# Cross attention of one layer: the helpers' banks, the places of the maxima, and one more addition on GpSimd

## The edit

- The turn and the outputs leave the ring: they take their place in the rotation of the three scores banks. ScalarE, no longer VectorE, copies the turned rows.
- The ring holds maxima alone. They stand at listed tiles, each before or behind the value products due there.
- GpSimd adds the two halves of its sums at each head's end; the outputs then need one denominator product of each query block instead of two (three instead of four in the last head).
- The first turn moves behind the forming of values. VectorE waits for the bias at the first maximum, not ahead of the second split of the context; loads of queries, second leading rows and first keys are issued behind three context loads.

```diff
-    EVENTS, OUT_AT, TURN_AT = QUADS + 2, 2, 15
-    BEGUN = EVENTS - 1 - TURN_AT
+    BEFORE, BEHIND = 0, 1
+    MAXIMA_AT = [(1, BEFORE), (5, BEFORE), (8, BEHIND), (11, BEFORE), (14, BEHIND), (20, BEFORE), (23, BEHIND), (29, BEFORE),
+                 (32, BEHIND), (38, BEFORE), (41, BEFORE), (44, BEHIND), (50, BEFORE), (54, BEFORE), (57, BEFORE), (62, BEFORE)]
+    TURN_AT, OUT_AT = (53, BEHIND), (10, BEFORE)
+    BEGUN = sum(at > TURN_AT for at in MAXIMA_AT)
...
-    POOL_OPS = [len(on) - 1 for on in on_pool]
+    POOL_OPS = [len(on) for on in on_pool]
...
-    def events(n, tile):
-
-        for i in range(EVENTS):
-            if i * TILES // EVENTS == tile:
-                if i == OUT_AT:
-                    return [("out", n - 1, 0)] if n > 0 else []
-                if i == TURN_AT:
-                    return [("turn", n + 1, 0)] if n + 1 < XH else []
-                count = n * QUADS + QUADS + BEGUN + i - (i > OUT_AT) - (i > TURN_AT)
-                return [("max", count // QUADS, count % QUADS)] if count < XH * QUADS else []
-        return []
+    def maxima(n, at):
+
+        if at not in MAXIMA_AT:
+            return []
+        count = QUADS + n * QUADS + BEGUN + MAXIMA_AT.index(at)
+        return [divmod(count, QUADS)] if count < XH * QUADS else []
...
+    slots = [("turn", 0, 0)]
+    for n in range(XH):
+        for tile in range(TILES):
+            slots.append(("score", n, tile))
+            for place in (BEFORE, BEHIND):
+                if (tile, place) == OUT_AT and n > 0:
+                    slots.append(("out", n - 1, 0))
+                if (tile, place) == TURN_AT and n + 1 < XH:
+                    slots.append(("turn", n + 1, 0))
+    slots.append(("out", XH - 1, 0))
+    slot_of = {slot: i for i, slot in enumerate(slots)}
...
+        def slot_free(index):
+
+            kind, n, tile = slots[index]
+            return (s["p"], n * TILES + tile + 1) if kind == "score" else (s["row"] if kind == "turn" else s["given"], n + 1)
...
-            load_q(0)
-            load_q(1)
-            load_leading(1)
-            sp.dma_start(words(m["k"][3 * XD + 1:ROWS_K, 0]), scr["ones"][:, 0:QLEN]).then_inc(s["rows0"], 16)
-            load_k(0)
             for j in range(VT):
                 if j + 2 < VT:
                     sp.wait_ge(s["lo"], j + 1)
                     sp.dma_start(raw[:, j % 2], ins["ctx"][j + 2]).then_inc(raw_in[j % 2], 16)
+                if j == 2:
+                    load_q(0)
+                    load_q(1)
+                    load_leading(1)
+                    sp.dma_start(words(m["k"][3 * XD + 1:ROWS_K, 0]), scr["ones"][:, 0:QLEN]).then_inc(s["rows0"], 16)
+                    load_k(0)
...
-                if entry > 0:
-                    pe.wait_ge(s["ring_out"], entry)
...
+            def leading(n, idx):
+                c, qb = idx // QB, idx % QB
+                if idx == 0:
+                    pe.wait_ge(qm_in[n % 2], n // 2 * 64 + 64)
+                    pe.wait_ge(km_in[n % 2], n // 2 * 64 + 64)
+                if n * QUADS + idx > 0:
+                    pe.wait_ge(s["looked"], n * QUADS + idx)
+                for r in range(4):
+                    rows = slice(r * XD, (r + 1) * XD)
+                    last = nc.tensor.matmul(g["ps"][:, R + r, :], m["qm"][rows, n % 2, qb * P:(qb + 1) * P], m["km"][rows, n % 2, c, :],
+                                            start=True, stop=True)
+                last.then_inc(s["found"], 1)
+
+            def slot_bank(kind, n, tile=0):
+                index = slot_of[kind, n, tile]
+                if index >= SBANKS:
+                    pe.wait_ge(*slot_free(index - SBANKS))
+                return g["ps"][:, SCORES + index % SBANKS, :]
+
+            def turn(n):
+                pe.wait_ge(s["maxed"], n + 1)
+                out = slot_bank("turn", n)
+                for qb in range(QB):
+                    last = nc.tensor.matmul(out[3 * XD:ROWS_K, qb * P:(qb + 1) * P], m["row"][:, qb, :], g["ident"][:], start=True, stop=True)
+                last.then_inc(s["turned"], 1)
+
+            def outputs(n):
+                pe.wait_ge(s["out_read"], n + 1)
+                pe.wait_ge(s["sum_pool"], DONE_POOL[n + 1])
+                if n == XH - 1:
+                    pe.wait_ge(s["sum_dve"], len(on_vector) - 1)
+                out = slot_bank("out", n)
+                parts = [m["sums"][:, n % 2, 0:BANK]] + ([late_sums[:, 0:BANK], late_sums[:, BANK:2 * BANK]] if n == XH - 1 else [])
+                for qb in range(QB):
+                    at = slice(qb * P, (qb + 1) * P)
+                    nc.tensor.matmul(out[:, qb * P:qb * P + XD + 1], m["o"][:, at], g["fold"][:], start=True, stop=False)
+                    for i, part in enumerate(parts):
+                        last = nc.tensor.matmul(out[:, qb * P + XD:qb * P + XD + 1], part[:, at], m["ones"][:, 0:1],
+                                                start=False, stop=(i == len(parts) - 1))
+                last.then_inc(s["folded"], 1)
...
-                if count >= SBANKS:
-                    pe.wait_ge(s["p"], count - SBANKS + 1)
-                nc.tensor.matmul(g["ps"][:, SCORES + count % SBANKS, :], keys, m["q"][0:ROWS_K, n % 2, :], start=True, stop=True
+                nc.tensor.matmul(slot_bank("score", n, tile), keys, m["q"][0:ROWS_K, n % 2, :], start=True, stop=True
...
-                    for event in beside(j, t):
-                        through_ring(event)
+                    for head, idx in beside(j, t):
+                        leading(head, idx)
             pe.wait_ge(s["vout"], VT * NC4)
+            turn(0)
             for n in range(XH):
                 for tile in range(TILES):
                     scores(n, tile)
-                    due(n, tile)
-                    for event in events(n, tile):
-                        through_ring(event)
+                    for place in (BEFORE, BEHIND):
+                        if place == BEHIND:
+                            due(n, tile)
+                        for head, idx in maxima(n, (tile, place)):
+                            leading(head, idx)
+                        if (tile, place) == OUT_AT and n > 0:
+                            outputs(n - 1)
+                        if (tile, place) == TURN_AT and n + 1 < XH:
+                            turn(n + 1)
             for tile in range(LAG):
                 due(XH, tile)
-            for event in after:
-                through_ring(event)
+            outputs(XH - 1)
...
+            def take_row(n):
+                act.wait_ge(s["turned"], n + 1)
+                bank = SCORES + slot_of["turn", n, 0] % SBANKS
+                nc.scalar.copy(m["q"][3 * XD:ROWS_K, n % 2, :], g["ps"][3 * XD:ROWS_K, bank, :]).then_inc(s["row"], 1)
...
+            take_row(0)
...
+                    if tile == TURN_AT[0] and n + 1 < XH:
+                        take_row(n + 1)
...
-                    pool.wait_ge(s["ring_in"], entry_of["out", n - 2, 0] + 1)
+                    pool.wait_ge(s["folded"], n - 1)
...
+                pool.wait_ge(s["sum_pool"], DONE_POOL[n + 1] - 1)
+                nc.gpsimd.tensor_tensor(mine[:, 0:BANK], mine[:, 0:BANK], mine[:, BANK:2 * BANK], ALU.add).then_inc(s["sum_pool"], 1)
...
-                elif kind == "turn":
-                    nc.vector.tensor_copy(m["q"][3 * XD:ROWS_K, n % 2, :], g["ps"][3 * XD:ROWS_K, R, :]).then_inc(s["row"], 1)
-                    dve.wait_ge(s["row"], n + 1)
-                    dve.sem_inc(s["ring_out"], 1)
...
+            def give(n):
+                dve.wait_ge(s["folded"], n + 1)
+                out = g["ps"][:, SCORES + slot_of["out", n, 0] % SBANKS, :].rearrange("p (q c) -> p q c", q=QB)
+                nc.vector.reciprocal(m["den"][:, n % 2], out[:, :, XD]).then_inc(s["inv"], 1)
+                dve.wait_ge(s["inv"], n + 1)
+                nc.vector.tensor_tensor(g["o"][:, n], out[:, :, 0:XD], m["den"][:, n % 2].unsqueeze(2).to_broadcast([P, QB, XD]),
+                                        ALU.mult).then_inc(s["given"], 1)
...
-            dve.wait_ge(s["bias"], 16 * WIDE)
...
+                        if head == 0 and idx == 0:
+                            dve.wait_ge(s["bias"], 16 * WIDE)
+                        look(head, idx)
```

More of the change, by code:

```diff
@@ L365, in cross_attention @@
     LEAD, SPARE = 6, 4
-    def events(n, tile):
-        for i in range(EVENTS):
-            if i * TILES // EVENTS == tile:
-                if i == OUT_AT:
-                    return [("out", n - 1, 0)] if n > 0 else []
-                if i == TURN_AT:
-                    return [("turn", n + 1, 0)] if n + 1 < XH else []
-                count = n * QUADS + QUADS + BEGUN + i - (i > OUT_AT) - (i > TURN_AT)
-                return [("max", count // QUADS, count % QUADS)] if count < XH * QUADS else []
-        return []
-    before = [("max", 0, i) for i in range(QUADS)] + [("turn", 0, 0)] + [("max", 1, i) for i in range(BEGUN)]
+    def maxima(n, at):
```

(53 more changed lines are left out.)

## What the kernel has to compute

```python
qm = _split_heads(q @ Wq.T + bq)
km = _split_heads(k @ Wk.T + bk)
vm = _split_heads(v @ Wv.T + bv)
scores = jnp.einsum('bnlh,bnph->bnlp', qm, km) / np.sqrt(HEAD_DIM).astype(np.float32)
scores = jnp.where(mask, scores, MASK_FILL)
attn = jax.nn.softmax(scores, axis=-1)
out = jnp.einsum('bnlp,bnph->bnlh', attn, vm)
```

## Baseline

| | us |
|---|---|
| time, median of 3 runs (2012.83 to 2017.28) | 2017.05 |
| profiled execution, its own time | 2029.25 |
| its span on core 2, the slowest (all cores: 1991.2 to 2027.5) | 2027.5 |
| first to last scores matmul of the heads, on core 2 | 469.9 to 1416.5 |
| TensorE busy | 1822.1 (90%) |
| VectorE / ScalarE / GpSimd busy | 1209.4 / 983.5 / 815.7 |

### One profiled run, no edit

One profiled execution on the slowest core, in us unless ns is written; L12 is line 12 of the kernel. 1 busy time (PEld: TensorE's weight loads), 2 busy tenths in 40 slices (PEclk: granted clock), 3 DMA queues, 4 the chain that ended last, 5 costly groups with the idle time before them and its releaser, 6 DMA issues. The chain is left out here.

```text
span 2027.5 us, 24908 instructions; the slowest of 8 cores (1991.2 to 2027.5 us)
## 1 busy us (share of the span) xinstructions
PE 1822.1 (90%) x9398; PEld 1056.4 (52%) x9398; DVE 1209.4 (60%) x1318; ACT 983.5 (49%) x1549; POOL 815.7 (40%) x382
## 2 busy tenths in 40 slices
PE   4999689999999999999999999999797997289999
PEld 2887567774333333333333333333585766168887
DVE  3676423435667666666766666762545863767776
ACT  2333223235556555656655656657233542056665
POOL 0000000005778877878877777885003640000000
PEclk8999778889999999999999999999798997589999
DMA  5799884457543345444344454330253321339995
GB/s 174 226 291 282 251 213 142 159 156 177 116 98 82 79 103 110 98 98 87 82 107 99 101 111 89 80 97 1 99 192 110 109 78 46 141 117 336 332 333 200
DMA packets 171100, 294.18 MB, mean 145 GB/s; under 512 B 14114, under 2 KB 92578, under 8 KB 157602
## 3 DMA queue, kind: packets, MB, share of 16 engines
q1 hardware_dynamic: 170980, 292.58, 51.7%
HBM read 231.37 MB, written 61.16 MB: 144 GB/s over the span
## 5 line engine op out<-in xcount | busy, mean ns | idle before, releaser
L671 DVE CUSTOM_DVE_ANT_0 ps<-ps,xa_bias 128x2048 f32<-128x2048 f32 x256 | 588.7, 2300 | 312.5 <-PE ps L515 312.5
L658 POOL TENSOR_TENSOR xa_sums<-xa_p,xa_sums 128x1024 f32<-128x1024 f32 x294 | 698.3, 2375 | 142.1 <-ACT xa_p L639 118.7
L639 ACT ACTIVATE xa_p<-ps 128x512 f32<-128x512 f32 x1024 | 557.9, 597 | 375.4 <-PE ps L545 375.2
L545 PE MATMUL ps<-xa_q,xa_k 98*128 98x512 f32 x1024 | 395.3, 465 | 1.0 <-ACT xa_p L626 0.7
L561 PE MATMUL ps<-xa_p,xa_v 128*32 128x512 f32 x2048 | 388.0, 629 | 0.0
L563 PE MATMUL ps<-xa_p,xa_ones 128*32 128x512 f32 x704 | 383.5, 628 | 0.0
L545 PEld LDWEIGHTS ps<-xa_q,xa_k 98*128 98x128 f32 x1024 | 172.4, 195 | 303.3 <-ACT xa_p L639 230.3
L658 POOL TENSOR_TENSOR xa_sums<-xa_p 128x1024 f32<-128x1024 f32 x16 | 37.6, 2350 | 540.2 <-ACT xa_p L639 540.2
L515 PE MATMUL ps<-xa_km,xa_qm 32*128 32x512 f32 x1024 | 133.7, 511 | 48.6 <-DVE xa_mx L671 39.3
L582 PE MATMUL ps<-w_wv_hi,xa_k 128*128 128x512 f32 x512 | 146.7, 435 | 27.1 <-DVE xa_k L692 27.1
L1464 DVE TENSOR_TENSOR ex_w_lo<-m_parts,ex_w_hi 128x2048 fp32r<-128x2048 f32 x64 | 146.0, 2282 | 2.2 <-ACT ex_w_hi L1437 2.2
(11 more groups left out here) (201 smaller groups left out, 2311.9 us busy)
## 6 DMA issues: line engine op xcount, KB each, us to landing
m_parts<-in_w_gate_up SPq DMA_DIRECT2D x64, 1024.0 KB, 6.8
xa_k<-scr_k SPq DMA_DIRECT2D x192, 256.0 KB
c_raw<-in_ctx SPq DMA_DIRECT2D x32, 1024.0 KB, 10.1
xa_km<-scr_k SPq DMA_DIRECT2D x64, 256.0 KB, 5.7
scr_v<-xa_p SPq DMA_DIRECT2D x16, 1024.0 KB, 5.7
xa_v<-scr_v SPq DMA_DIRECT2D x32, 512.0 KB, 8.9
scr_k<-proj_khi SPq DMA_DIRECT2D x15, 1024.0 KB, 10.6
scr_k<-proj_klo SPq DMA_DIRECT2D x15, 1024.0 KB, 14.9
```

The source lines that it names most:

```text
L545: nc.tensor.matmul(g["ps"][:, SCORES + count % SBANKS, :], keys, m["q"][0:ROWS_K, n % 2, :], start=True, stop=True).then_inc(s["scored"], 1)
L639: nc.scalar.activation(m["p"][:, pair % RING, tile % 2 * BANK:(tile % 2 + 1) * BANK], g["ps"][:, SCORES + count % SBANKS, :], ACT.Exp, sca ...
L658: nc.gpsimd.tensor_tensor(mine, m["p"][:, pair % RING, :], mine if i > 1 else m["p"][:, (n * PAIRS + on_pool[n][0]) % RING, :], ALU.add).t ...
L671: nc.vector.tensor_tensor_reduce(out=products, in0=products, in1=m["bias"][:, c].rearrange("p r x -> p (r x)"), scale=1.0, scalar=-3.0e38, ...
```

## Timing with the edit

Run time went down by 4.8%.

The changed kernel takes 1919.01 us (median of 4 runs, 1916.36 to 1924.29) against 2017.05 before: a ratio of 0.9524, with a 95% interval from 0.9507 to 0.9542. The profiled executions differ by more, 1916.1 against 2027.5 us of span, because in the one of before core 2, from which the rows of before are read, formed its values at a granted clock of 0.81 and began its heads at 469.9 us.

A forecast was written before the change was run, and what follows sets the result against it. TensorE's in-order issue and draining bound the heads: some 3.2 us a head, about 48 over 15 heads, plus about 8 from the clock, with the start's 2 us cancelled by the first turn, gave 1961 us, range 1932 to 1986.

The forecast's parts named there:

- Fewer cut runs of scores: In the heads, events cutting a run of three scores fall from twelve to three; nine runs fewer give about 1.8 us a head.
- Shorter outputs: In each head, dropping half of the denominator products from outputs of 2.67 us saves about 0.9 us.
- Waits for VectorE: In the heads, better spaced maxima cut TensorE's waits of some 2.3 us a head, a gain of 0.3 to 0.6.
- Slow clock: Half-clock spells in the heads begin near the outputs; shorter outputs may avoid some: 0 to 30 us, likeliest about 8.
- The start: Ahead of the heads, removing the bias wait gives 2 us; the first turn, now exposed, takes 2.
- The way to the other side: Denser TensorE work brings the heads to clock 0.81, a head's work to about 63.7 us, the end near 2085; slower: 0.06.
- the "about 2 us" that were to stay: In each head, waits for VectorE left over because maxima at 41, 57 and next 1 come about 0.5 early, the turn 0.3.

## Looking back

### Why the prediction was too small

The kernel went from 2017.05 to 1919.01 us; 1961 was forecast, with 1932 to 1986 as the range. The main cause was named rightly: the heads, which TensorE bounds by what it issues in order, shrank from 944.0 to 860.5 us (median of the cores); the heads also begin about 11 us earlier, which was not forecast. The parts of the change in turn, each as a kernel of its own, in the heads: adding the halves of the sums on GpSimd alone 944.0 to 919.9 us; moving outputs and turn to the scores' banks as well (with the new start, which lies ahead of the heads) 897.0; the new places as well 860.5. Three terms were too small. The slow clock's gain still lay within the 0 to 30 us given for it; with 24 instead of 8 us there, 1961 would have become 1945, still inside. The two terms that left their bounds are the waits for VectorE, by 11 to 16 us over 15 heads, and the start, by 11 us: these led out of the range.

- **Fewer cut runs of scores, 1.8 us a head: right.** The runs went from 34 to 25 a head, and by the distance of starts that is worth 1.84 us.
- **Shorter outputs, 0.9 us a head: right.** They went from 2.67 to 1.71 us. One more addition on GpSimd did fit: in a window of the heads GpSimd was busy 52.89 of 60 us.
- **Waits for VectorE, a gain of 0.3 to 0.6 us a head: too small; 1.35 was measured.** The prediction took the 2.3 us of idle time a head that the profile lists for all of the waiting. By the distances between the starts of matmuls TensorE waited 4.32 us a head before and 2.97 after. The rest of a wait hides in the draining of the matmul before it. The two kinds of number must not be mixed: the "about 2 us" that were to stay come from how early each event stands at its place, and the 2.3 us from which they were taken off from idle time. One wait was also forecast too short: the turn's, 0.3 against 1.15 us.
- **Slow clock, a gain of 8 us in the likeliest case and of 30 at most: within its bounds, but too small.** Counted from about 10 us into the heads, the loss to a granted clock below full fell from 33.5 to 9.6 us, a gain of 24, three times the likeliest case. The prediction had the place right: the stretches at 0.50, half clock, begin next to the outputs. With the halves not added and all else changed, the loss was 26.7 us and the kernel took 1949.73 us: the length of the outputs' thin matmuls (33 columns and 1) counts. It doesn't decide alone. With the maxima, outputs and turn back at their old, even places there was no loss, although scores were cut and TensorE waited 4.14 us a head, so cut runs and spread waits do not bring the clock down by themselves. With the halves added alone in the kernel before, 20.8 us of loss stayed; there TensorE waits 0.4 us directly ahead of the outputs. And in the changed kernel seven of 43 stretches at half clock follow a long wait and no outputs.
- **The start, a gain of 2 us cancelled by the first turn: wrong.** The prediction put the wait for the bias at 2 us. On core 2, from which it read its rows, TensorE waited 2.08 us for the third split of the context, but 8.01 us for the second, the one that VectorE held back until the bias had come; over the eight cores the two waits made up 9.8 us in the median. After, five cores have neither. The first turn costs 1.7 us there, close to the 2 forecast. With loads and bias wait put back alone, the heads began at 448.7 instead of 437.3 us and the kernel took about 14 us longer.
- **The way to the other side, heads at the granted clock of 0.81 that was read where values were formed: did not come.** With denser work the granted clock over the heads was 0.99 on core 4 (from 530 to 1270 us). Two of the eight cores had the 0.81 in the profiled execution of before.

From outputs to outputs a head at full clock went from 58.27 to 54.12 us: 4.15 us less instead of 3.2, some 62 us over 15 heads instead of 48. That leaves some 21 of the heads' 83.5 us for the clock, where the prediction had 8 (the 24 us above weigh a stretch by its granted clock; a stretch that lost 3.4 us so made its head 3.0 us longer). With the 11 us at the start instead of 0, these make up nearly all of the difference between 56 and 98 us. The few microseconds left were not taken apart by any experiment.

The Trainium skill, page "TensorE: Matmul & The Clock Gate", section "What's actually happening", says of the clock gate that it is set "based on how busy the PE has been recently". The traces agree as far as they go: the falls to 0.50 follow the outputs (all 77 before, 36 of 43 after) or a long wait, and they became fewer and shorter as the outputs went from 24 thin matmuls to 16.

What stays open is why the changed kernel keeps 4 to 6 stretches at half clock a core, and the same kernel with the maxima, outputs and turn back at their even places none, with outputs of the same 1.71 us. At the outputs the two differ in what stands next to them: in the changed kernel a four of maxima, two scores, the outputs, one score and another four; with even places value products, two scores, the outputs, one score and value products. No run varied that alone, nor the 0.4 us of waiting ahead of the outputs that the kernel with the halves added alone has.

### What to carry to other kernels

On an engine that issues in order, count the switches between kinds of matmuls and measure waits by the distance of starts against undisturbed neighbours, since listed idle time leaves out what draining covers. Price thin matmuls by the clock as well as by their own length: here 0.9 us of them a head brought 17 us of slow clock over 16 heads. A wait placed ahead of work that doesn't need it, like that for the bias, is worth all that it delays: look for the first instruction behind it, since a window that begins later shows only the tail (2.08 us here, with 8.01 us just ahead of it).

### What the hardware showed unexpectedly

A tiny operation on VectorE can last until the operation that runs on GpSimd ends. The sign change of 128x4 maxima took 0.43 us before and 1.25 us after, and in both its end falls on the end of an addition on GpSimd. Timelines of core 4, before and after, and last the first head's sign change after, when GpSimd has no work yet:

```profile
1042.05 2.37 POOL L658 TENSOR_TENSOR xa_sums<-xa_p,xa_sums 128x1024 f32<-128x1024 f32 x1
...
1043.81 0.17 DVE L676 TENSOR_REDUCE xa_top<-xa_mx 128x4 f32<-128x16 f32 x1
1044.02 0.43 DVE L678 TENSOR_SCALAR xa_row<-xa_top 128x4 f32<-128x4 f32 x1
```

```profile
649.69 4.87 POOL L685 TENSOR_TENSOR xa_sums<-xa_p,xa_sums 128x1024 f32<-128x1024 f32 x2
...
650.62 0.17 DVE L702 TENSOR_REDUCE xa_top<-xa_mx 128x4 f32<-128x16 f32 x1
650.83 1.25 DVE L704 TENSOR_SCALAR xa_row<-xa_top 128x4 f32<-128x4 f32 x1
...
652.13 1.04 PE L529 MATMUL ps<-all_ident,xa_row 128*2 128x128 f32 x8 [1.08 <-DVE xa_row L704]
```

```profile
405.74 0.17 DVE L704 TENSOR_SCALAR xa_row<-xa_top 128x4 f32<-128x4 f32 x1
```

Before, the addition ends at 1044.42 and the sign change at 1044.45; after, the first of the two additions ends at about 649.69 + 2.38 = 652.07 and the sign change at 652.08. The other 14 heads of core 4 show the same in either kernel, with 0.02 to 0.03 us between the two ends. The reduction just ahead took 0.17 us under the same additions. Without an addition beside it, the sign change takes 0.17 us too: so on all eight cores in the first head, in either kernel. This lengthening is most of the turn's wait of 1.15 us. The Trainium skill, page "GPSIMD Engine Reference", section "Specifications", has GpSimd's SBUF interfaces shared with VectorE, with contention for some of VectorE's instructions; the traces agree for the sign change. That the addition holds it up is read from the matching ends and from the first head, where the addition is missing.

Second, the clock of 0.81 while values were formed was not common to a die: in the profiled execution of before, cores 2 and 3 had it from 280 to 430 us, and cores 0 and 1 of the same die had 1.00 in that stretch.
